# An early-fusion kernel: the start rebuilt around both first tiles, and the fourth block's product moved ahead of a low part

## The edit

All mask and weight slices are summed, masked and centred first; mask buffers go from 3 to 6. The small parameter loads move from the queue of SyncE to that of ScalarE. Blocks 1 to 7 of the first eight are gathered and encoded between the first eight pieces of the first weight. Tiles 0 and 1 leave the tile loop: tile 1's first layer accumulates in `psB`, both tiles' norms are done ahead of the second weight's pieces, the second half of the text is encoded between the last pieces (two blocks) and during tile 1's second layer (six blocks), and this second layer now comes ahead of tile 2's first. GpSimd goes on with the powers after that layer. In every text tile the fourth block (its copy on ScalarE, its products and scan on VectorE) is put ahead of the second norm's last steps on ScalarE, and of `finish` and `z_low` on VectorE; its own low part stays behind them.

```diff
@@ -59,6 +59,8 @@
     LOGS = 10
     CONSTS = 12
     LA = 7
+    PARAMS_AT = 2
+    HEAD_SLOTS = (10, 13)
     assert D == 1024 and V == 64 and 2 * V == P and N == 64 and H == P
     assert TILES == 4 and CH % 4 == 0 and GROUPS == NB == 8
 
...
         sig = z
+        spare = Ut[:, :, :, :].rearrange("p a b c -> p (a b c)")
         w2hi_i = w2[0][:, :, :].rearrange("p a b -> p (a b)").bitcast(I32)
         w2lo_i = w2[1][:, :, :].rearrange("p a b -> p (a b)").bitcast(I32)
-        MB = 3
-        mk = [s32[1][:, :, :].rearrange("p a b -> p (a b)").bitcast(I32),
-              z_parts[:, :, :].rearrange("p a b -> p (a b)").bitcast(I32),
-              w2[1][:, 0:2, :].rearrange("p a b -> p (a b)").bitcast(I32)]
+        MB = 6
+        mk = [w2[1][:, 2 * n:2 * n + 2, :].rearrange("p a b -> p (a b)").bitcast(I32) for n in range(4)] + \
+             [s32[1][:, :, :].rearrange("p a b -> p (a b)").bitcast(I32),
+              z_parts[:, :, :].rearrange("p a b -> p (a b)").bitcast(I32)]
         tok_heads = tok[:, :, :, :].rearrange("p b c (a h) -> p (b c) a h", a=2)
         x_nat = U[0:H2, :, :, :].rearrange("p a b c -> p (a b c)")
         ai_nat = Yb[0:H2, 0, :, :, :].rearrange("p a b c -> p (a b c)")
...
@@ -241,7 +244,7 @@
 
         def whole(eng, tile):
 
-            for j in range(TILES):
+            for j in range(2, TILES):
                 tile(0, j)
             with eng.Fori(1, NB - 2) as g:
                 for j in range(TILES):
...
@@ -297,23 +303,7 @@
                 sp.dma_start(cb_nat[half * V:(half + 1) * V, :], codebook).then_inc(ld_cb, 16)
...
+            for r in range(KT):
                 load_w1(r)
             sp.dma_start(w2hi_i.rearrange("p (r k) -> p r k", r=KT), packed.rearrange("(r p) k -> p r k", p=P))\
                 .then_inc(ld_pk, 16)
...
@@ -363,6 +353,15 @@
                         sp.sem_inc(turn_allowed, 1)
                         turn_h((j // 2 + 1) % 2, half)
 
+            sp.wait_ge(hot_ready, 1)
+            load_idx(1, 0)
+            turn_z(0, (z_hi, z_lo))
+            turn_z(1, z_last)
+            sp.wait_ge(hrow_ready, 2)
+            for half in range(2):
+                sp.wait_ge(lo_ready, KT + 4 * half + 4)
+                sp.sem_inc(turn_allowed, 1)
+                turn_h(1, half)
             whole(sp, tile)
             turn_z(TILES * NBT - 1, z_last)
             store(NBT - 1, 2)
...
-            def layer1(q, i, j, h):
-                after(pe, h1_ready, 2 * (i - 1) + h + 1)
+            def layer1(q, i, j, h, bank=psA):
+                if bank is psA:
+                    after(pe, h1_ready, 2 * (i - 1) + h + 1)
                 for k in range(KT):
                     if j % 2 == 0 and h == 0:
                         pe.wait_ge(hi_ready, KT * q + k + 1)
                         pe.wait_ge(lo_ready, KT * q + k + 1)
-                    product1(j, h, k)
+                    product1(j, h, k, bank)
 
...
@@ -497,29 +499,52 @@
                 after(pe, mask_read, r - 1)
                 pe.matmul(psA[:, r % 2, 0:32], blocks[:, :], mred[:, r % 2, :], start=True, stop=True)\
                     .then_inc(mask_spread, 1)
-                if r == 0:
+                if r == PARAMS_AT:
                     turn_parameters()
-                if r < KT - 1:
-                    gather(0, r + 1, 0)
             pe.wait_ge(mask_read, KT)
             pe.wait_ge(w1_squared, KT)
             pe.matmul(psA[:, 0, 0:KT], ones[:, :], squares[:, 0, :], start=True, stop=True).then_inc(sum_spread, 1)
             pe.wait_ge(centred, KT)
-            pe.wait_ge(mask_read, KT)
             pe.wait_ge(tok_taken, 3)
             pe.wait_ge(sig_read, 1)
-            pe.wait_ge(lo_ready, KT)
-            turn_weights(0, lambda r: w1_nat[:, r, :], lambda m: None, lambda h, k: product1(0, h, k))
-
-            def before_w2(slot):
-                def step(m):
-                    if m % KT == 0:
-                        pe.wait_ge(w2_built, 4 * (m // KT) + 4)
-                    if m == 2:
-                        pe.wait_ge(h1_ready, 4)
-                    if m in (7, 11):
-                        slot(2 + m // 11)
-                return step
+
+            def encoded_product(h, k):
+
+                if h == 0:
+                    pe.wait_ge(hi_ready, k + 1)
+                    pe.wait_ge(lo_ready, k + 1)
+                product1(0, h, k, psA)
+
+            def next_gather(m):
+
+                if m < KT - 1:
+                    gather(0, m + 1, 0)
+
+            turn_weights(0, lambda r: w1_nat[:, r, :], lambda m: None, next_gather, encoded_product)
+
+            for h in range(2):
+                layer1(0, 1, 1, h, psB)
+            spread_sum(1, sq8[:, :], psT)
+
+            def before_w2(m):
+
+                if m % KT == 0:
+                    pe.wait_ge(w2_built, 4 * (m // KT) + 4)
+                if m == 2:
+                    pe.wait_ge(h1_ready, 4)
+
+            def second_gather(m):
+
+                if m in HEAD_SLOTS:
+                    gather(1, HEAD_SLOTS.index(m), 1)
+
+            pe.wait_ge(w_scaled[1], 1)
+            pe.wait_ge(z_turned, 32)
+            turn_weights(1, w2_nat, before_w2, second_gather, lambda h, k: product2(h, k, (z_hi, z_lo)))
+            rest = KT - len(HEAD_SLOTS)
+            for h in range(2):
+                layer2(1, h, z_last, lambda k: gather(1, len(HEAD_SLOTS) + rest * h // 2 + k // 2, 1)
+                       if k % 2 == 0 and k // 2 < rest // 2 else None)
 
             def tile(g, j):
                 i, q, kind = TILES * g + j, 2 * g + j // 2, makes(g, j)
...
-                second = not (first or w2_turns)
                 slot(0)
-
-                if first:
-                    layer1(0, 1, 1, 0)
-                elif second:
-                    layer1(q, i, j, 0)
-                if w2_turns:
-                    spread_sum(1, sq8[:, :], psT)
+                layer1(q, i, j, 0)
                 slot(1)
-                if first:
-                    layer1(0, 1, 1, 1)
-                elif second:
-                    layer1(q, i, j, 1)
+                layer1(q, i, j, 1)
                 if isinstance(g, int) and (g, j) == (NB - 1, 2):
                     spread_sum(2, kmax[:, :], psT)
-                if w2_turns:
-                    pe.wait_ge(w_scaled[1], 1)
-                    pe.wait_ge(z_turned, 32)
-                    turn_weights(1, w2_nat, before_w2(slot), lambda h, k: product2(h, k, (z_hi, z_lo)))
-                else:
-                    slot(2)
+                slot(2)
                 group = group_of(g, j)
                 if group is not None:
                     token_group(group)
+                second = not (isinstance(g, int) and (g, j) == (0, 2))
                 if second:
                     layer2(i - 1, 0, (z_hi, z_lo))
-                if not w2_turns:
-                    slot(3)
+                slot(3)
                 if second:
                     layer2(i - 1, 1, (z_hi, z_lo))
 
...
                                scale=rowscale[:, col:col + 1]).then_inc(hhi_ready, 1)
 
-            def std(l, i, j):
+            def std(l, i, j, squared=None):
 
                 act.wait_ge(mean_of_rows[l], i + 1)
-                after(act, zlo_ready, i)
-                act.activation(z[:, :], hrow[j][:, :], ACT.Square, bias=row_mean[l][:, 0:1],
+                if squared is None:
+                    after(act, zlo_ready, i)
+                act.activation(z[:, :] if squared is None else squared, hrow[j][:, :], ACT.Square, bias=row_mean[l][:, 0:1],
                                accum_out=row_var[l][:, 0:1]).then_inc(var_ready[l], 1)
                 act.wait_ge(var_ready[l], i + 1)
                 act.activation(ln[l][:, 5:6], row_var[l][:, 0:1], ACT.Sqrt, bias=eps[:, :], scale=1.0 / D)\
                     .then_inc(std_ready[l], 1)
 
 
+            def normalised(i, j):
+
+                act.wait_ge(ln_step[1], LNS * i + LN_OUT)
+                after(act, zlo_ready, i)
+                act.activation(z[:, :], hrow[j][:, :], ACT.Identity, bias=ln[1][:, 4:5],
+                               scale=ln[1][:, 3:4]).then_inc(z_ready, 1)
+                after(act, z_turned, 32 * i)
+                act.wait_ge(z_ready, i + 1)
+                act.activation(z_rows[0], z[:, :], ACT.Copy, scale=ZS).then_inc(zhi_ready, 1)
+
+            for n, v in enumerate((inv_A_real, A_imag)):
+                act.dma_start(ai_nat[:, n * P:(n + 1) * P].rearrange("h (a n) -> h a n", a=2),
+                             v.rearrange("(a h) n -> h a n", a=2)).then_inc(ld_tok, 16)
+            act.dma_start(b_nat[:, 0:2 * P].rearrange("h (a n) -> h a n", a=2),
+                         B.rearrange("(a h) n r -> h a (n r)", a=2)).then_inc(ld_tok, 16)
+            for hh in range(2):
+                act.dma_start(ein[hh * N:(hh + 1) * N, 0, :],
+                             log_dt[hh * H2:(hh + 1) * H2].rearrange("(a h) -> a h", a=1).broadcast_to([N, H2]))\
```

(301 more changed lines are left out.)

79 lines of the change are left out of this document (9 added, 70 removed).

## The program it belongs to

```python
# tokens: x (8,128,64,2) with a diagonal state-space kernel -> K (8,128,1024)
dtA = A * dt[:, None]
Cc = Bc[None] * Cc * (jnp.exp(dtA) - 1.0) / A
K = 2.0 * jnp.einsum('chn,hnl->chl', Cc, jnp.exp(dtA[:, :, None] * ell)).real
# text: x_txt (8,512) -> (8,512,1024)
chars = char_codebook[idx]
trigrams = chars * jnp.roll(chars_m1, 1, axis=-1) * jnp.roll(chars_m2, 2, axis=-1)
hdc = 0.7 * trigrams + 0.3 * chars
txt = jnp.einsum('ts,bsd->btd', M, hdc)          # M: decay 0.95 ** (t - s), rows normalised
h = jnp.concatenate([K, txt], axis=1)            # (8, 640, 1024)
# attn: a 32 x 32 block is kept where the mask has any one
h = h + jnp.einsum('bsk,nk->bsn', layernorm(h), weight * elem_mask)
# ffn: two nibbles of each packed word are two weights
w = (offs.astype(jnp.float32) - 8.0) * scales + w_ortho
h = h + jnp.einsum('bsi,oi->bso', layernorm(h), w)
```

## Baseline

| | before |
|---|---|
| time, median of 3 (lowest to highest) | 1035.77 us (1033.17 to 1037.13) |
| the profiled execution's own time | 1034.13 us |
| its span | 1032.4 us |
| mean granted clock | 0.978 |
| PE busy | 951.9 us (92%) |
| DVE (VectorE) busy | 697.4 us (68%) |
| ACT (ScalarE) busy | 458.7 us (44%) |
| POOL (GpSimd) busy | 367.9 us (36%) |
| chain that ended last | PE 60%, DVE 20%, issue 10%, ACT 8% |
| PE busy, 80-90 / 90-100 / 100-110 us | 5.41 / 3.07 / 4.47 us |
| granted clock there | 0.98 / 0.50 / 0.50 |
| PE busy in 250-500 us | 242.14 of 250 us |

### Its profile

The page is one execution under the profiler, slowest core; times in us unless marked ns, Lnnn a source line. Parts: engine busy times, 40 slices in busy tenths (PEclk is TensorE's granted clock), DMA queues, the critical chain, the costliest instruction groups (busy, mean ns, idle before and its releaser), DMA issues.

```text
span 1032.4 us, 14602 instructions
## 1 busy us (share of the span) xinstructions
PE 951.9 (92%) x4658; PEld 468.3 (45%) x4658; DVE 697.4 (68%) x1549; ACT 458.7 (44%) x780; POOL 367.9 (36%) x492
## 2 busy tenths in 40 slices
PE   3395789999989999998999899999998999999998
PEld 2152444444534544454445445444544444444443
DVE  6979978787777677668766767777877454344432
ACT  3784654444344434443444344444433455354321
POOL 3850099890740092039006600838482000000000
PEclk9997899999999999999999999999999999999999
DMA  9751122433314222222333242323232333422512
GB/s 269 256 149 21 27 61 61 87 65 90 82 41 86 61 66 61 66 61 66 76 92 69 58 85 62 67 62 67 62 62 62 62 74 94 78 62 62 107 56 61
DMA packets 184553, 81.46 MB, mean 79 GB/s; under 512 B 171840, under 2 KB 175040, under 8 KB 184512
## 3 DMA queue, kind: packets, MB, share of 16 engines
q1 hardware_dynamic: 184512, 80.94, 33.5%
HBM read 18.00 MB, written 20.97 MB: 38 GB/s over the span
## 4 chain that ended last, share of the span: by engine, by line
PE 60%; DVE 20%; issue 10%; ACT 8%; DMA 1%; SPq 1%; DVEq 0%; ACTq 0%
PE psA L403 10%; PE psA L404 10%; PE psA L405 10%; PE psB L419 8%; PE psB L421 8%; PE psB L420 8%; DVE s L828 3%; PE psT L438 3%; DVE hrow L974 2%; DVE prod L820 2%; DVE prod L816 2%; ACT z L611 2%; ACT z L688 2%; ACT z_parts L692 1%; DVE w_lo L798 1%
## 5 line engine op out<-in xcount | busy, mean ns | idle before, releaser
L403 PE MATMUL psA<-w_hi,s_hi 128*128 128x512 f16 x640 | 246.4, 385 | 1.9 <-DVE w_lo L798 1.8
L404 PE MATMUL psA<-w_lo,s_hi 128*128 128x512 f16 x640 | 246.3, 385 | 0.0
L405 PE MATMUL psA<-w_hi,s_lo 128*128 128x512 f16 x640 | 245.7, 384 | 0.0
L419 PE MATMUL psB<-w_hi,z_hi 128*128 128x512 f16 x624 | 237.0, 380 | 2.4 <-DVE w_lo L798 2.4
L420 PE MATMUL psB<-w_lo,z_hi 128*128 128x512 f16 x624 | 237.0, 380 | 0.0
L421 PE MATMUL psB<-w_hi,z_lo 128*128 128x512 f16 x624 | 237.0, 380 | 0.0
L611 ACT ACTIVATE z<-hrow,row_mean 128x1024 f32<-128x1024 f32 x80 | 91.9, 1148 | 172.4 <-DVE row_mean L955 105.2
L581 ACT ACTIVATE s_hi<-s 128x256 f16<-128x256 f32 x160 | 66.5, 416 | 224.1 <-DVE s L828 222.6
L1299 POOL TENSOR_TENSOR zg<-zp,ones 128x80 f32<-128x80 f32 x16 | 5.8, 364 | 299.8 <-PE psT L438 299.8
L962 DVE SCALAR_TENSOR_TENSOR hrow<-psB,ws,hrow 128x512 f32<-128x512 f32 x80 | 59.7, 746 | 71.0 <-PE psB L421 70.9
L835 DVE TENSOR_TENSOR s_lo<-s,s_hi 128x256 f16<-128x256 f32 x160 | 85.7, 539 | 29.4 <-ACT s_hi L581 29.4
(11 more groups left out here) (209 smaller groups left out, 1322.2 us busy)
## 6 DMA issues: line engine op xcount, KB each, us to landing
out<-hrow SPq DMA_DIRECT2D x39, 512.0 KB, 3.2
tok<-in_L_attn_weight SPq DMA_DIRECT2D x8, 512.0 KB, 6.5
tok<-in_L_ffn_w_ortho SPq DMA_DIRECT2D x6, 512.0 KB, 4.2
w_hi<-in_L_ffn_base_packed SPq DMA_DIRECT2D x1, 2048.0 KB, 10.3
s<-in_L_attn_mask SPq DMA_DIRECT2D x3, 512.0 KB, 6.8
z_parts<-in_L_attn_mask SPq DMA_DIRECT2D x3, 512.0 KB, 6.4
idx<-in_x_txt SPq DMA_DIRECT2D x8, 129.0 KB, 3.3
idx<-in_x_txt SPq DMA_DIRECT2D x8, 128.0 KB, 3.6
```

Source lines behind the costliest of these rows:

```text
L403: pe.matmul(psA[:, h, :], hi, wh, start=(k == 0), stop=False)
L404: pe.matmul(psA[:, h, :], hi, wl, start=False, stop=False)
L405: mm = pe.matmul(psA[:, h, :], lo, wh, start=False, stop=(k == KT - 1))
L419: pe.matmul(psB[:, h, :], z_cols[0][:, k, :], wh, start=(k == 0), stop=False)
```

## Measured

The kernel now needs 2.4% less time.

| | before | after |
|---|---|---|
| time, median | 1036.45 us (4 runs) | 1011.15 us (1008.68 to 1011.85, 4 runs) |
| ratio, 95% interval | 1 | 0.9758 [0.973, 0.9785] |
| span of the profiled execution | 1032.4 us | 1009.5 us |
| mean granted clock | 0.978 | 0.986 |
| VectorE busy | 697.4 us | 705.3 us |

The change takes 25 us off. These are lines of the page after: the busy times by engine, the granted clock in 40 slices (its zero-to-nine scale; every slice behind 177 us is at 9), and the chain that ended last.

The account below looks back on a forecast made before the run. TensorE was taken to bound the steady loop, VectorE and the order of its work the head; 1035.8 - 13 (loop) - 3 (head) = 1020 us, range 1009 to 1032 us.

Parts of the forecast that it names:

- the mechanism in the loop: Steady loop: the fourth block's product, put ahead of residual and low part, frees the bank before the next tile's gather.
- the head's term: Head, before the steady loop: both tiles' norms come ahead of the second weight; 3 us gained in all.
- The loop's term: Steady loop, 160 to 850 us: seven TensorE waits, 15.7 us together, each lose 1.8 us; 13 us come off.
- The wait of 4.08 us inside the second weight: Head: TensorE's wait at 106.56 us was to fall away, though the path through the norms still leaves TensorE idle.
- The 10 us gained in the masking phase: Head: first weight's sums come about 10 us sooner; nearly all that work is paid between the weight's pieces instead.
- The norm that comes later: Loop's text tiles: the norm comes one to two microseconds later, with a whole first layer before it is needed.
- The way to the other side: Head costs 15 us more than masking gives, loop's wait moves to next gather: about 1045 us; slower given 0.05.

## Looking back

### Why the total was right, with its two terms wrong

The prediction was 1020 us (1009 to 1032) from 13 us gained in the loop and 3 us in the head; 1011.15 us was measured against 1036.45 us before, ratio 0.9758 [0.973, 0.9785]. The direction held, and so did the mechanism in the loop; the sign of the head's term did not. The time lies in the range, but both terms of the sum were off, in opposite directions, so a part of the closeness is luck.

**The main cause.** The gain is the order of the fourth block's product in the tiles of the loop: VectorE's multiplication that frees the bank for TensorE's next gather of codebook rows. With that order alone, on the old head, the kernel took 1009.48 us against 1034.59 us, ratio 0.9751 [0.9712, 0.9791]. In the kernel before, once per batch, TensorE waited up to 2.7 us with a gather for a product of VectorE that stood behind the low part of the second norm, of 2.77 us (294.11 to 296.88 us); after the change the same gather, at 298.16 us, waits for nothing.

**Why once per batch.** The low part usually takes 1.2 us; beside GpSimd's copy, which began at 293.45 us and ran 2.34 us, it took 2.77 us. With these copies cut to one column each and the order left as before, it took 1.23 us, the waits in the loop fell from 15.7 to 6.7 us, and the kernel took 1020.38 us against 1035.14 us (ratio 0.9864 [0.9831, 0.9898]). The Trainium skill, "SBUF — State Buffer", section "Who interferes with whom", says that a VectorE instruction with two SBUF inputs contends with a GpSimd instruction that reads SBUF, that the ports they share are held as an exclusive lock, and that the order of issue decides which of the two is blocked. The trace agrees: GpSimd's copy ended at 295.79 us, and the low part 1.09 us behind it, a little less than the 1.22 us that it takes alone; where the low part began 0.15 us ahead of the copy instead (728.97 us), it took 1.23 us and the copy 3.29 us. After the change the stretched low part is still there (2.67 us beside a copy of 2.61 us); it is only no longer between a bank and its gather. The 1.0 us of each long wait that stayed with the copies cut went with the order too; what makes these tiles late by it was not tested.

**The loop's term, 13 us forecast, about 25 us measured.** The step that failed was to count the waits alone, and only 1.8 us of each. All 15.7 us went: after the change VectorE has the next product at 302.49 us, ahead of the gather at 303.67 us, stretched low part or not. And each wait had a tail: in five of seven cases the granted clock was low for some microseconds behind it (0.58 from 297.3 to 300.7 us); behind the wait that ended at 297.26 us the next gather came 7.51 us later instead of 5.51. The tails of all seven were worth 9.6 us. The Trainium skill, "TensorE: Matmul & The Clock Gate", section "HAM oscillation — how this bites in real kernels", tells of this switching of the clock where TensorE idles between groups of products; the trace agrees in its sign, but behind two of the seven waits hardly anything was lost (0.3 us, at a granted clock of 1.00), and one of these two was as long as the others (2.53 us).

**The head's term, 3 us gained in the forecast, a loss measured.** With the rebuilt head alone, and the loop's order as before, the kernel took 1040.32 us against 1034.59 us: ratio 1.0044 [1.0015, 1.0073], some 4.6 us slower. The forecast followed the head through the second weight, and up to the first gather of tile 2 a gain is there: the new head is 3.1 us ahead (140.30 us with 10.4 us more of products done, against 133.00 us; against two other traces of the old head, at 135.26 and 136.85 us, it is 5.4 and 7.0 us). The wait of 4.08 us inside the second weight went, and the norms did leave TensorE idle, as forecast: it waits 10.8 us in one piece ahead of that weight, where the kernel before waits 2.5 us, and from 60 to 130 us its waits add up to 19.0 us against 20.3. The step that failed is that the forecast stopped there and left out tile 2 itself, the first tile that is left in the loop. Its partner, the second layer of tile 1, had been moved ahead of it, so TensorE has one layer of products in this tile while VectorE has a whole tile's norms and encodings. From 150 to 160 us TensorE is busy for 2.54 us and VectorE for 9.47 us; TensorE waits 4.43 and 3.37 us for products, and again pays in clock (0.54 from 160.5 to 164.0 us). At the second gather of tile 3 the changed kernel is 4.6 us behind the kernel before. How much is lost hangs on the order of the fourth block in this tile as well: with the old order the waits there were 4.45 and 5.56 us, and that gather came at 170.94 us; with the new order and the old head it came at 165.73 us, only 1.9 us ahead of the changed kernel's 167.61. So the two effects don't simply add: 25 us gained and 4.6 us lost would make 20 us, and 25 us were measured. With one gather of tile 2 moved ahead, these waits fell from 7.8 to 4.8 us, which speaks for VectorE's chain as what holds them, though the time of that kernel (1009.68 us) can't be told from the changed one's.

**The 10 us gained in the masking phase** were there (the first weight's sums at 41.16 us instead of 50.94 us) and were paid back, as forecast: the encodings went between the pieces of the first weight, whose last low part begins at 73.86 us, 1.6 us later than in the trace before.

**The norm that comes later** cost nothing, as forecast. That ScalarE's copy moved too was not weighed in the forecast: with VectorE's new order alone the kernel took 1019.03 us (ratio 0.9837 [0.9797, 0.9878]), 8 us more than with both.

**The way to the other side, put at about 1045 us,** was a head that costs 15 us more than it gives and a loop whose wait only moves. Its sum does not come out of this condition, which would make 1035.8 + 15 = 1051 us. Neither part came true.

**Open.** With the new order of the loop the rebuilt head is neither shown to help nor to hurt: the ratio is 0.9758 [0.973, 0.9785] with it and 0.9751 [0.9712, 0.9791] without it. A head that is rebuilt without emptying tile 2 was not tried.

### What to carry to other kernels

A short wait of the engine that bounds a loop costs more than its own length when its clock falls after it; count the distance between two equal instructions across the wait against the same distance elsewhere, not the wait's row alone. Where an in-order engine both frees a buffer for the bounding engine and does work that nobody waits for soon, the freeing instruction goes first, above all where the other work can be stretched by a neighbour. When work is moved ahead out of a pair that hid another engine's work, look at the tile that stays behind: it has lost its cover.

### What the runs showed of the hardware

- A wait of TensorE of about 2.5 us was followed by a stretch of low clock in most cases and by none in one: the same step took 7.51, 7.12, 5.82, 7.35, 7.02 and 7.51 us behind six waits of 2.50 to 2.67 us, and 5.51 us where there was none. The granted clock over the first four microseconds was 0.57 to 0.63 behind five of them and 1.00 behind the one with 5.82 us.
- Behind six waits of 1.02 to 1.12 us (GpSimd's copies cut short) the same step took 5.82 us each time, and the granted clock was 1.00.
- VectorE's low part of 128x1024 took 1.22 us in most tiles and 2.67 to 2.78 us where it began 0.7 to 1.0 us into a GpSimd copy of 2.34 to 2.62 us; it ended 1.09 us after that copy in the two tiles shown. Where it began 0.15 us ahead of the copy it took 1.23 us, and the copy 3.29 us.
